# Router products with the padded router columns as weights, three strips in one bank, one copy and one transposition

## The diff under test

For pairs 2 to 15 the operands change sides: the router columns, padded with zeros from 8 to 32, are the weights (128x32), and the tokens (128x110) stream over them. The three token tiles go to three strips of 32 partitions of bank 4, the tile being the inner loop. VectorE copies the 96x110 result to a tile in SBUF, TensorE transposes it back to tokens by rows, between the halves of `mix_values`, and VectorE's three small operations read the transposed result, now between the two `heads_out`. Pairs 0 and 1 stay as they were. The counts of the semaphores follow.

```diff
-        G = sb("G", [128, KD, NE])
+        G_all = sb("G", [128, KD, 32])
+        G = G_all[:, :, 0:NE]
...
+            zT = sb1("zT", [96, A])
...
-        def route_place(n):
-            return (2, SCRATCH + n * RT * NE) if n < 2 else (4, 0)
+        def route_count(n):
+            return n + 1 if n < 2 else 2 * n - 1
+
+        def turn_count(n):
+            return 2 * n
+
+        def z_count(n):
+            return 4 * n - 1
+
+        def u_count(n, r=RT - 1):
+            return RT * n + r + 1 if n < 2 else z_count(n) + r + 1
...
                 if n >= 2:
-                    pe.wait_ge(u_ready, RT * (n - 1))
-                at_bank, at_col = route_place(n)
+                    pe.wait_ge(u_ready, u_count(n - 1))
+                if n >= 2:
+                    for k in range(KD):
+                        for r in range(RT):
+                            mm = pe.matmul(bank(4)[32 * r:32 * r + 32, 0:A], G_all[:, k, :],
+                                           xnT[:, n % 2, k, r * A:(r + 1) * A],
+                                           start=(k == 0), stop=(k == KD - 1), skip_group_check=True)
+                    mm.then_inc(route_done, 1)
+                    return
...
+            def turn_route(n):
+                pe.wait_ge(u_ready, z_count(n))
+                pe.transpose(bank(4)[0:A, 128:128 + 96], zT[:, :], ident[0:96, 0:96]).then_inc(route_done, 1)
...
                 if has_s and b != B - 1:
                     mix_values(b, 0)
+                    if u == 1 and n >= 1 and n + 1 < NPAIR:
+                        turn_route(n + 1)
                     mix_values(b, 1)
...
+            def copy_route(n):
+                dve.wait_ge(route_done, route_count(n))
+                dve.tensor_copy(zT[:, :], bank(4)[0:96, 0:A]).then_inc(u_ready, 1)
+
             def router_part(n):
-                dve.wait_ge(route_done, n + 1)
+                dve.wait_ge(route_done, route_count(n) if n < 2 else turn_count(n))
...
-                if u == 1 and n >= 1 and n + 1 < NPAIR:
-                    router_part(n + 1)
+                late_route = u == 1 and n >= 1 and n + 1 < NPAIR
+                if late_route:
+                    copy_route(n + 1)
...
                 if has_s:
                     heads_out(b, 0)
+                if late_route:
+                    router_part(n + 1)
+                if has_s:
                     heads_out(b, 1)
```

More of the change, by code:

```diff
@@ L492, in rstd1 @@
                 if n >= 3:
-                    pool.wait_ge(u_ready, RT * (n - 2))
+                    pool.wait_ge(u_ready, u_count(n - 3))
                     apart(pool)
@@ L688, in copy_xnT @@
                         act.wait_ge(xnK_ready, 2 * n - 2)
-                        act.wait_ge(route_done, n - 1)
+                        act.wait_ge(route_done, route_count(n - 2))
                     act.activation(xnT[:, n % 2, c, 0:PAIR], bank(7 - c)[:, 0:PAIR], ACT.Copy).then_inc(xnT_ready, 1)
@@ L907, in row_scores @@
                     if n >= 5 and n % 2 == 1:
-                        pe.wait_ge(u_ready, RT * (n // 2 + 1))
+                        pe.wait_ge(u_ready, u_count(n // 2))
                 if free is not None:
@@ L954, in mix_values @@
                 if c == 0 and b == 1:
-                    pe.wait_ge(u_ready, RT * 2)
+                    pe.wait_ge(u_ready, u_count(1))
                 if c == 1 and b <= 1:
@@ L1007, in route @@
                 if n >= 2:
-                    pe.wait_ge(u_ready, RT * (n - 1))
-                at_bank, at_col = route_place(n)
+                    pe.wait_ge(u_ready, u_count(n - 1))
[7 more added lines that the diff above has]
+                    return
+                at_col = SCRATCH + n * RT * NE
                 for r in range(RT):
                     for k in range(KD):
-                        mm = pe.matmul(bank(at_bank)[0:A, at_col + r * NE:at_col + (r + 1) * NE],
+                        mm = pe.matmul(bank(2)[0:A, at_col + r * NE:at_col + (r + 1) * NE],
                                        xnT[:, n % 2, k, r * A:(r + 1) * A], G[:, k, :],
@@ L1322, in residual @@
                 dve.wait_ge(bp_added, RT * p + r + 1)
-                dve.wait_ge(u_ready, RT * p + r + 1)
+                dve.wait_ge(u_ready, u_count(p, r))
                 dve.tensor_tensor(HL[0:A, p, r, :], HL[0:A, p, r, :], bank(project_bank(p, r))[0:A, 0:DL], ALU.add)\
@@ L1370, in router_rows @@
                 dve.wait_ge(vec_in, 16)
+                dve.memset(G_all[:, :, NE:32], 0.0)
                 for k in range(KD):
@@ L1391, in router_constant @@
                 dve.wait_ge(router_ready, 4)
+            def copy_route(n):
+                dve.wait_ge(route_done, route_count(n))
+                dve.tensor_copy(zT[:, :], bank(4)[0:96, 0:A]).then_inc(u_ready, 1)
             def router_part(n):
-                dve.wait_ge(route_done, n + 1)
+                dve.wait_ge(route_done, route_count(n) if n < 2 else turn_count(n))
                 dve.wait_ge(spread_ready, n + 1)
-                at_bank, at_col = route_place(n)
                 for r in range(RT):
-                    dve.scalar_tensor_tensor(U[0:A, n, r, :], bank(at_bank)[0:A, at_col + r * NE:at_col + (r + 1) * NE],
-                                             spread[0:A, n % 3, r:r + 1], bpe[0:A, D:DL], ALU.mult, ALU.add)\
-                       .then_inc(u_ready, 1)
+                    src = bank(2)[0:A, SCRATCH + (n * RT + r) * NE:SCRATCH + (n * RT + r + 1) * NE] if n < 2 else \
+                        bank(4)[0:A, 128 + 32 * r:128 + 32 * r + NE]
+                    dve.scalar_tensor_tensor(U[0:A, n, r, :], src, spread[0:A, n % 3, r:r + 1], bpe[0:A, D:DL],
+                                             ALU.mult, ALU.add).then_inc(u_ready, 1)
             def round_of(b):
```

## What the kernel has to compute

```
h = concat([cls, x_patches @ W_lin.T + b_lin] + pos, txt)      # 32 sequences of T = 165 tokens, D = 256
h = h + attn(layernorm(h))          # 16 heads of 16, causal, every fourth key masked
x_flat = layernorm(h)
xn     = x_flat * rsqrt(mean(x_flat**2) + EPS) * norm_weight
logits = xn @ router_w.T + router_b           # 8 experts
gates, idx = top_k(softmax(logits).T, 5280 // 8)
for each expert: ye = gelu(xn[idx] @ fc1.T + b1) @ fc2.T + b2   # FF = 1024
h = h + scatter_add(ye * gates) / gate_sums
```

## The kernel as it stood

| what | value |
|---|---|
| time, median of 3 runs | 807.24 us (804.72 to 810.0) |
| the profiled execution: its time / its span | 809.98 us / 808.2 us |
| granted TensorE clock, mean | 0.936 |
| busy: PE / PEld / VectorE / ScalarE / GpSimd | 722.6 / 664.5 / 577.4 / 384.6 / 399.3 us |
| chain that ended last: PE / DVE / issue | 82% / 5% / 5% |

### Its profile

One profiled execution on the slowest core, in us unless ns is written; L12 is line 12 of the kernel. 1 busy time (PEld: TensorE's weight loads), 2 busy tenths in 40 slices (PEclk: granted clock), 3 DMA queues, 4 the chain that ended last, 5 costly groups with the idle time before them and its releaser, 6 DMA issues.

```text
span 808.2 us, 18719 instructions
## 1 busy us (share of the span) xinstructions
PE 722.6 (89%) x6762; PEld 664.5 (82%) x6762; DVE 577.4 (71%) x1383; ACT 384.6 (48%) x826; POOL 399.3 (49%) x582
## 2 busy tenths in 40 slices
PE   6899999999999999999997113599999999999994
PEld 5778889888888988888975013599999999999993
DVE  0355878888878877887875678758778787787451
ACT  0223445545445545545533371163745747466460
POOL 4323455565656656556644360314553736447334
PEclk9998999999999999999999655589999999999998
DMA  9856566687678677568661621103434344333123
GB/s 303 228 98 90 87 100 131 123 122 119 123 116 125 106 104 98 107 107 126 109 96 36 222 94 52 35 12 92 132 56 142 54 133 102 83 95 50 31 24 34
DMA packets 80999, 82.80 MB, mean 102 GB/s; under 512 B 35737, under 2 KB 73863, under 8 KB 80780
## 3 DMA queue, kind: packets, MB, share of 16 engines
q1 hardware_dynamic: 67132, 65.34, 41.0%
q0 software_dynamic: 11840, 11.12, 8.6%
q10 hardware_dynamic: 1936, 5.15, 2.1%
HBM read 35.02 MB, written 16.22 MB: 63 GB/s over the span
## 4 chain that ended last, share of the span: by engine, by line
PE 82%; DVE 5%; issue 5%; DMA 4%; POOL 1%; ACT 1%; SPq 1%; POOLq 0%; DVEq 0%; ACTq 0%
PE ps_all L1212 15%; PE ps_all L1232 14%; PE ps_all L963 10%; PE ps_all L944 7%; PE ps_all L973 5%; PE ps_all L921 5%; PE ps_all L880 5%; PE ps_all L918 3%; PE ps_all L890 3%; PE ps_all L899 3%; DVE r_arena L1512 2%; PE ps_all L1176 2%; PE ps_all L1012 2%; DMA H<-emb 2%; PE ps_all L1246 1%
## 5 line engine op out<-in xcount | busy, mean ns | idle before, releaser
L560 POOL TENSOR_SCALAR_AFFINE_SELECT r_arena<-r_arena 126x660 f32<-126x660 f32 x128 | 98.4, 769 | 153.6 <-ACT r_arena L719 153.6
L653 POOL DMA_INDIRECT out<-r_arena x48 | 83.4, 1737 | 114.6 <-DVE r_arena L1691 102.6
L1351 DVE TENSOR_REDUCE mx<-ps_all 128x4 f32<-128x504 f32 (+1 forms) x160 | 105.4, 670 | 24.6 <-PE ps_all L921 24.1
L719 ACT ACTIVATE r_arena<-ps_all 126x660 f32<-126x660 f32 x128 | 92.3, 721 | 62.8 <-PE ps_all L944 61.5
L1362 DVE RECIPROCAL r_arena<-ps_all 128x165 f32<-128x165 f32 x64 | 76.1, 1189 | 34.0 <-PE ps_all L963 34.0
L1713 DVE TENSOR_TENSOR hT_lo<-r_arena,hT_hi 128x330 fp32r<-128x330 f32 x128 | 63.3, 501 | 40.7 <-ACT r_arena L821 40.7
L640 POOL DMA_INDIRECT xe<-xn_rows,r_arena x48 | 59.9, 1249 | 61.2 <-issue 34.3
L944 PE MATMUL ps_all<-Qp,Kp 98*126 98x166 f32 x512 | 85.3, 290 | 4.9 <-ACT r_arena L719 3.2
L921 PE MATMUL ps_all<-Kp,Qp 96*65 96x56 f32 (+1 forms) x512 | 89.1, 293 | 0.0
L819 ACT ACTIVATE hT_hi<-ps_all,vec_s 128x330 fp32r<-128x330 f32 x128 | 68.8, 538 | 38.0 <-PE ps_all L1212 37.3
L1212 PE MATMUL ps_all<-xeT_hi,W_hi 128*128 128x330 f32 x256 | 83.6, 326 | 1.1 <-DVE xeT_lo L1705 1.1
(11 more groups left out here) (192 smaller groups left out, 1688.5 us busy)
## 6 DMA issues: line engine op xcount, KB each, us to landing
H<-w SPq DMA_DIRECT2D x16, 1024.0 KB, 6.4
Qp<-q_hi SPq DMA_DIRECT2D x64, 166.0 KB, 3.9
Kp<-k_hi SPq DMA_DIRECT2D x128, 63.0 KB, 4.1
Qp<-q_lo SPq DMA_DIRECT2D x32, 166.0 KB, 4.6
out<-H SPq DMA_DIRECT2D x16, 330.0 KB
xn_rows<-r_arena SPq DMA_DIRECT2D x16, 330.0 KB
Kp<-k_lo SPq DMA_DIRECT2D x64, 63.0 KB, 4.1
H<-h SPq DMA_DIRECT2D x11, 346.5 KB, 3.9
```

The costliest lines, as they stand in the source:

```text
L560: pool.affine_select(PT[0:S, g, :, :], PT[0:S, g, :, :], [[0, 4], [STEP - 1, T]], ALU.is_ge, 0.0, base=STEP - 2, channel_multiplier=-STEP) ...
L653: pool.indirect_dma_start(rows_out, bass.IndirectOffsetOnAxis(tok[0:A, e % NTB, a:a + 1], 0), yw[0:A, a, :], None, bounds_check=NTOK - 1, ...
L719: act.activation(PT[0:S, g, :, :].rearrange("p (k h) t -> p k h t", k=2), pair[:, :, :, 0:T], ACT.Exp, scale=float(HD) ** -0.5).then_inc(e ...
L1351: dve.tensor_reduce(dst, src, AX.X, ALU.max).then_inc(max_ready, 1)
```

## A guess before measuring

TensorE was taken to bound the kernel: 1.09 - 0.40 - 0.24 = 0.45 us saved per odd round, cut by the mask to 0.3 to 0.38 us, some 4.5 us in 14 rounds; forecast 802.8 us, range 799.5 to 807.0 us.

## Measured

Run time stayed within half a per cent, down by 0.38%.

| | before | changed |
|---|---|---|
| median of 9 runs | 807.6 us | 804.18 us |
| lowest to highest | 804.41 to 810.33 us | 803.26 to 806.08 us |
| ratio, 95% interval | | 0.9962 (0.9944 to 0.9979) |
| span of the profiled execution | 808.2 us | 801.8 us |

What follows compares the result with a forecast made beforehand.

Steps and rivals of the forecast that it cites:

- What bounds the stretch: Around the routing: TensorE's matmuls follow one another; twelve routing records take 1.09 us, set by loading 110 weight columns.
- The strips: In the routing: three strips side by side bring a record to 33 ns, the twelve records to 0.40 us.
- The way back: Between the halves of the value mixing: one added transposition, 0.09 us, plus about 0.15 us for switching strips and full array.
- The mask as the limit: At the second half of the mixing: GpSimd's mask is ready at 250.28 us, so only about 0.38 us can be gained.
- I expect no wait of TensorE from that: On VectorE: one more copy, about 0.3 us, and small operations (0.49 us) moved behind the first heads output don't delay TensorE.
- The strongest way to the other side: Ahead of the transposition: late copy or strips not overlapping stall TensorE 0.6 us a round beyond the saving; 815 us.

## Afterwards

### Why the prediction was right, and which step missed

Swapping the operands of the routing and laying its three token tiles into three strips made the kernel 3.1 us faster (ratio 0.9962, interval 0.9944 to 0.9979). In the first stage one round treats one sequence, and every second one, the odd rounds, holds a routing. The odd rounds became 0.36 us shorter because the strips run side by side; the even rounds became 0.17 us longer because their first scores now wait for a small transfer. I had forecast 4.4 us less, 802.8 us; 804.18 us was measured, inside the range. The range reached from 799.5 to 807.0 us, wider than the step that missed was large, so the time alone would not have shown the miss; the lengths of the rounds do.

**What bounds the stretch: right.** The prediction read from the chain that TensorE's instructions follow each other without a gap, so that time taken out of the routing comes off the round; the round did follow. That the loading of 110 weight columns, and not the 8 streamed columns, costs the old routing its 1.09 us was argued from 91 ns a record. No run varied the weight columns with 8 streamed ones, so it stays argued.

**The strips: right.** It put the routing at 0.40 us, from the mixing of values, which already ran in four strips; 0.41 us and 0.02 us for the last records were measured. With all three tiles in one strip and nothing else changed the routing took 1.16 us, the odd rounds 12.00 us and the kernel 812.08 us, ratio 1.0051. So the exchange of the operands with its short loads is worth nothing without strips side by side: 1.16 us against 1.09 us before. The Trainium skill's page "TensorEngine Tiling (Array Packing)", section "When to Use Tiling", names the exchange of streaming and stationary side together with column tiles for a right side of at most 64 columns, and four tiles for 32; the trace agrees that the two belong together, with a factor of 1.16 / 0.41 = 2.8 for three strips. The order of the products hardly matters: with the two products of a strip next to each other it took 0.43 us.

**The way back: right in the first part, a little too cheap in the second.** One transposition was put at 0.09 us and the two switches between strips and the full array at 0.15 us, 0.24 us together. No run shows the 0.15 us by itself. The transposition takes 0.23 us of the chain, but the two halves of the mixing sum to 2.45 us where they took 2.38 us before. TensorE's own saving is thus 1.09 - 0.43 - 0.23 - 0.07 = 0.36 us a round and not the 0.45 us of the prediction. What the 0.07 us are is not shown. VectorE's copy of 0.23 us ends 0.67 us before TensorE asks for it.

**The mask as the limit: right in size, but it does not end the wait yet.** The prediction said that no more than 0.38 us can be gained in a round, since the second half of the mixing needs a mask from GpSimd. The rounds gained 0.36 us, and the mask is ready 0.10 us before that half starts. With copy and transposition left out TensorE does wait for it, with the chain running through the exponential (0.73 us) and the mask (0.76 us), and the odd rounds became only 0.04 us shorter still, 0.41 us below the kernel before. So the limit is 0.41 us, and in the changed kernel TensorE's own 0.36 us came first. That two limits so close to each other gave the size of the forecast although one was taken for the other is in part luck.

**"I expect no wait of TensorE from that", and so 0.3 to 0.38 us kept in each of 14 rounds: here it missed.** It held for VectorE's moved operations, which was all that the sentence looked at. What it did not ask is what else has to be finished when the next round comes sooner. SyncE issues nine packing transfers, 0.64 us from one to the next, and only then the 10 KB of row maxima, which the next round's first scores need. Before the change these stood 11.62 + 1.12 = 12.74 us after the start of the odd round; now they would stand at 11.26 + 1.12 = 12.38 us. In nine of the 13 odd rounds compared the transfer was issued 9.4 to 9.6 us after that start, and the scores began 2.9 to 3.2 us later; in four it was issued at 10.3 to 10.8 us, and they began 2.1 to 2.4 us later. In ten of these rounds that was too late for 12.38 us: the scores began 12.46 to 12.91 us after the start, and only three of the ten would have been late for 12.74 us as well. So the mean even round went from 12.33 to 12.50 us, and 14 x 0.17 = 2.4 us of 13 x 0.36 = 4.7 us went back. The 14th odd round gained nothing: behind it the same transfer set the scores in both kernels, 12.42 us after the round's start before and 12.56 us after the change. The remaining 2.2 us agree with the 3.1 us measured, within its interval of 1.7 to 4.5 us. The Trainium skill's page "DMA: Bandwidth & Descriptors", section "Anatomy of one DMA — SWDGE (gpsimd) path", puts the fixed cost of a transfer at about 2.0 us whatever its size, for another issuing path; where the chain shows the 10 KB transfer here, it landed 2.1 to 3.1 us after its issue began, which is of that order.

Two runs carry this cause. With that one transfer issued by ScalarE in the odd rounds, behind its last exponential, the first scores of all 14 even rounds were back at 1.11 to 1.12 us after the round's start, eleven of these rounds were back at 12.32 to 12.35 us, and the time was 802.92 us, ratio 0.9931 (0.9901 to 0.996), near the forecast. The same move in the kernel before changed nothing clear of noise: ratio 0.9987 (0.997 to 1.0005).

**What stays open.** With the transfer moved, three of the 14 even rounds stayed at 12.49 to 12.56 us. They wait for the next thing on the same queue, the last transfer that packs k: in one of them it landed 4.29 us after its issue began, and the row scores behind the first scores started with it. In the changed kernel the wait for the maxima covered most of this one, so of the 2.5 us lost in the even rounds some 1.9 us are the maxima's transfer alone, and for the rest moving it does not help. Why an issue starts late or takes 1.5 to 1.8 us in some rounds is not shown.

**The strongest way to the other side** was that TensorE would stand still ahead of the transposition for a late copy. The copy was 0.67 us early, and this played no part.

### What to carry to other kernels

Where a product streams far fewer columns than it loads as weights, let the long side stream and lay independent tiles into strips of the array; it is their running side by side that paid here (0.41 us against 1.16 us in one strip), not the shorter load. Before counting a saving on the engine that bounds a loop, list everything else that the next iteration needs, transfers last in a queue included, and take the smallest slack as a second limit. And look at the neighbouring iterations for the loss: the untouched even rounds gave back half of what the odd ones had gained, 2.4 of 4.7 us.

### What the runs showed that I had not expected

- Two products of the same strip, one behind the other, do not hold up the next strip: 0.43 us for the routing's records against 0.41 us when the strips alternate. I had expected 0.7 to 1.0 us.
- Issuing a transfer costs SyncE time that does not go by its size: the 10 KB one took 0.68 us, those of 63 KB 0.60 us and one of these once 1.77 us, a store of 330 KB 0.42 us, and one of 5 KB 1.07 us. Ten in a round of 11.3 us, 0.64 us from one to the next, leave the last one little slack. On ScalarE the issue of the 10 KB took 0.62 us.
- There is always a next limit close behind. With the maxima's transfer moved, the last transfer of k held three even rounds. With the odd round 0.04 us shorter still, without copy and transposition, it held four, and for longer: the even rounds rose from a mean of 12.37 us to 12.48 us, in one execution each, which took back more than the odd rounds gained. How much of that is the shorter round and how much a late issue is not shown.
